# Complex-state attention of an audio tower: pairs of frames scanned as one, and its table work handed between GpSimd and ScalarE in steps

## What was changed

Two neighbouring frames form a block (`STRIDE = 2`), and the scan runs over blocks.

- **`drive`** (new L769) multiplies the same 736 elements as before, into one of two buffers `driven`. The drive table holds the even frame's factor multiplied by one more `r * r` (`starts`).
- **`add_blocks`** (new L551) is new: 8 products with the identity, 64 rows to 64 columns of the array, 184 columns of data each, add the frames of a block and put real and imaginary parts of 4 tiles side by side into banks 4 and 5 (`x` = 0 and 1). For `x` = 1 they also swap the halves of the partitions, so the four quarters of the array are all used.
- **Scans** (new L891): two a step, 2 x 4 x (2 + 23) = 200 columns each, with the decay `r * r` from SBUF and the blocks from PSUM.
- **`turn`** (new L906) multiplies each block's state by both frames' factors, 736 elements, into `back` (two buffers). A frame so gets what came in before its block; what came in in its own block is left out here.
- **`carry`** (new L915): two instructions that write into the banks of the blocks, after `add_blocks` of the next step.
- **`add_parts`** (new L566): 8 products of 64 rows to 64 columns, in place of 2 of the full array.
- **The near terms** left out above: GpSimd multiplies `q` by `k` of the same frame and of the frame before (`near_keys`, once a head), TensorE sums them with the weights `near_c` (new L581), VectorE multiplies by `v`, and both are added in the last projection.
- **`v`** is laid out by one fp32 product a tile, with weights that ScalarE copies (`lay_v`); the three bfloat16 parts are gone. `u` is 8 tiles ahead at first, then 10.
- **Tables** are built to 23 entries in levels 1 to 16 on GpSimd; the odd ones come from products with `next` on ScalarE, and GpSimd's sums (`make_odd`, `make_drives`) stand two to three steps after them. The drive tables' crossed halves are swapped by two DMAs a head (`cross`), on the queue that also loads the next stage's weights.
- **`tokenize`** has 11 more small VectorE operations, 12 more small DMAs, and 23 instead of 14 idle products.

```diff
-            def add_parts(n):
-                h, c = divmod(n, SPANS)
-                pe.wait_ge(turned, n + 1)
-                wait_from(pe, q_done, n)
-                for part in range(2):
-                    ins = nc.tensor.matmul(g.ps[:, Z_BANK, 0:TILES * SPAN].rearrange("p (a c) -> p a c", c=SPAN),
-                                           g.ident[:, :], state[h % 2][:, part, c, :, TERMS:],
-                                           start=(part == 0), stop=(part == 1))
+            def add_blocks(n):
+                pe.wait_ge(drive_done, n + 1)
+                wait_from(pe, scanned, n)
+                for p in range(STRIDE):
+                    for x in range(2):
+                        for side in range(2):
+                            rows = slice(side * HALF, (side + 1) * HALF)
+                            to = 1 - side if x else side
+                            ins = nc.tensor.matmul(rows_of_blocks()[to * HALF:(to + 1) * HALF, x, :, :, TERMS:], g.ident[rows, rows],
+                                                   driven[n % 2][rows, :, x * HALF_TILES:(x + 1) * HALF_TILES, p:SPAN:STRIDE], start=(p == 0),
+                                                   stop=(p == STRIDE - 1))
+                ins.then_inc(paired, 1)
...
+            for n in range(steps):
+                h, c = divmod(n, SPANS)
+                if n + 1 < steps:
+                    add_blocks(n + 1)
+                add_parts(n)
+                for m in ahead(n + 1):
+                    if m < LANE_TILES:
+                        fill_v(m)
...
             for n in range(steps):
                 h, c = divmod(n, SPANS)
-                dve.wait_ge(drive_done, n + 1)
                 if c == 0:
                     dve.wait_ge(decay_ready, h + 1)
-                else:
-                    dve.wait_ge(carry_step, carries)
+                dve.wait_ge(carry_step, n + 1)
                 wait_from(dve, turned, n)
+                scan(n)
                 turn(n)
-                if n + LEAD < LANE_TILES:
-                    make_u(n + LEAD)
                 if n:
                     with_q(n - 1)
+                for m in ahead(n):
+                    if m < LANE_TILES:
+                        make_u(m)
+                if c + 1 < SPANS:
+                    carry(n)
...
+            def carry(n):
+                h, c = divmod(n, SPANS)
+                pair, side = divmod(h, 2)
+                dve.wait_ge(paired, n + 2)
...
+                if builds:
+                    if at == (3 if pair else 7):
+                        done(coming.level_products(16))
+                        coming.level_sums(16).then_inc(levels_ready, 1)
+                    if at == (8 if pair else 10):
+                        make_odd(pair + 1)
+                    if at == (12 if pair else 13):
+                        make_drives(pair + 1, 0)
```

662 lines of the change are left out of this document (395 added, 267 removed).

## What the kernel has to compute

```python
q = (x @ wq_w.T + wq_b).reshape(batch, length, H, DQKV)      # H = 8 heads, DQKV = 32, length = 367
k = (x @ wk_w.T + wk_b).reshape(batch, length, H, DQKV)
v = (x @ wv_w.T + wv_b).reshape(batch, length, H, DQKV)
kv = jnp.einsum('blhi,blhj->blhij', k, v)
mag = jnp.abs(phazor)
ph = (phazor / mag * jnp.exp(-mag)).astype(jnp.complex64)
prog = jnp.power(ph[None], t)
filt = prog * phazor_init[None]
...
conv = jnp.fft.ifft(filt_fft[None] * kv_fft, axis=1)[:, :length]
conv_with_past = conv + last[:, None] * prog[None] * ph[None, None]
out_h = jnp.einsum('blhi,blhij->blhj', q, conv_with_past.real)
out = out_h.reshape(batch, length, H * DQKV) @ wout_w.T + wout_b
```

## Baseline

| what | us |
|---|---|
| median of 3 runs | 703.71 (696.69 to 711.37) |
| the profiled execution, its own time | 699.32 |
| its span (slowest core, 6) | 697.5 |
| spans of the 8 cores | 691.4 to 697.5 |
| the stage of the change, first scan to last product | 41.07 to about 279.6 |
| TensorE, VectorE, ScalarE, GpSimd busy | 534.3, 529.3, 307.1, 236.2 |

### Its profile

One profiled execution on the slowest core, in us unless ns is written; L12 is line 12 of the kernel. 1 busy time (PEld: TensorE's weight loads), 2 busy tenths in 40 slices (PEclk: granted clock), 3 DMA queues, 4 the chain that ended last, 5 costly groups with the idle time before them and its releaser, 6 DMA issues. The chain is left out here.

```text
span 697.5 us, 7517 instructions; the slowest of 8 cores (691.4 to 697.5 us)
## 1 busy us (share of the span) xinstructions
PE 534.3 (77%) x2310; PEld 292.3 (42%) x2310; DVE 529.3 (76%) x984; ACT 307.1 (44%) x678; POOL 236.2 (34%) x261
## 2 busy tenths in 40 slices
PE   6866666767768687898278889999888366668997
PEld 3423322323322233555043445778644211126776
DVE  7689999999999997553999995478552899933311
ACT  4356454543530000515455662343213598864542
POOL 6796683593754510200366661111200000000000
PEclk9979999998996859987568888899988655558999
DMA  4400000000000000660000000000430000000000
GB/s 125 124 0 0 0 0 1 0 1 1 0 1 0 0 0 1 192 194 1 0 1 0 0 1 1 1 1 1 120 123 1 1 0 1 0 0 1 1 1 11
DMA packets 8122, 15.90 MB, mean 23 GB/s; under 512 B 3889, under 2 KB 6674, under 8 KB 7314
## 3 DMA queue, kind: packets, MB, share of 16 engines
q1 hardware_dynamic: 8082, 15.42, 7.4%
HBM read 15.23 MB, written 0.19 MB: 22 GB/s over the span
## 5 line engine op out<-in xcount | busy, mean ns | idle before, releaser
L520 PE MATMUL ps<-phz_state,ident 128*128 128x368 f32 x256 | 113.2, 571 | 19.2 <-DVE phz_z L787 18.1
L704 POOL TENSOR_TENSOR phz_state<-phz_u,phz_drive 128x736 f32<-128x736 f32 x64 | 101.4, 1619 | 43.7 <-DVE phz_u L771 40.6
L807 DVE TENSOR_TENSOR_SCAN ps<-ps,phz_state 128x384 f32<-128x384 f32 x128 | 115.3, 947 | 0.1
L520 PEld LDWEIGHTS ps<-phz_state,ident 128*128 128x128 f32 x256 | 50.9, 220 | 59.9 <-issue 31.9
L1800 PE MATMUL ps<-wave_wav,wave_pick 128*32 128x367 f32 x256 | 42.8, 818 | 33.4 <-ACT wave_wav L1823 33.4
L1144 POOL TENSOR_TENSOR ssm_h<-ssm_u,ssm_b_lane 128x734 f32<-128x734 f32 x32 | 51.7, 1619 | 31.9 <-ACT ssm_b_lane L1124 25.7
L511 PE MATMUL ps<-phz_v_parts,phz_to_lanes 96*128 96x367 bf16 x64 | 21.8, 354 | 51.7 <-DVE phz_u L771 51.5
L778 DVE TENSOR_TENSOR phz_state<-ps,phz_turn 128x736 f32<-128x736 f32 x64 | 59.2, 925 | 2.2
L1077 PE MATMUL ps<-ssm_hc,ident 128*128 128x367 f32 x128 | 55.1, 564 | 0.0
L1218 DVE TENSOR_TENSOR_SCAN ssm_h<-ps,ssm_h 128x734 f32<-128x734 f32 x32 | 53.7, 1677 | 1.6 <-POOL ssm_h L1144 1.1
L1304 PEld LDWEIGHTS ps<-moe_w,moe_hid 128*128 128x128 f32 x384 | 45.9, 195 | 3.4 <-issue 0.6
(11 more groups left out here) (425 smaller groups left out, 963.9 us busy)
## 6 DMA issues: line engine op xcount, KB each, us to landing
moe_w<-in_moe_w SPq DMA_DIRECT2D x4, 2048.0 KB
moe_w<-in_moe_w SPq DMA_DIRECT2D x2, 1024.0 KB, 6.9
phz_wk<-in_wk_w SPq DMA_DIRECT2D x1, 512.0 KB
phz_wq<-in_wq_w SPq DMA_DIRECT2D x1, 512.0 KB
...
```

Of the source, the lines that this page charges most:

```text
L520: ins = nc.tensor.matmul(g.ps[:, Z_BANK, 0:TILES * SPAN].rearrange("p (a c) -> p a c", c=SPAN), g.ident[:, :], state[h % 2][:, part, c, :, ...
L704: ins = nc.gpsimd.tensor_tensor(state[h % 2][:, :, c, :, TERMS:], u[h % 2][:, :, c * SPAN:(c + 1) * SPAN].unsqueeze(1).broadcast_to(shape) ...
L807: nc.vector.tensor_tensor_scan(g.ps[:, STATE_BANK + part, 0:SCANNED], decays(h), mine, 0.0, ALU.mult, ALU.add).then_inc(scanned, 1)
```

## Measured

The kernel now needs 3.7% less time.

The changed kernel takes 671.18 us (median of 4 runs, 669.28 to 673.94) against 702.22 us: a ratio of 0.963 (95% interval 0.957 to 0.969), 31 us less. Eight more runs beside the last experiments gave 0.962 (0.956 to 0.969). The forecast was 680 us, with 660 to 716 as its range. Some executions of either kernel fall into a slower state, in which the cores of one die show a lower clock; every ratio here compares executions outside it. The profiled execution took 672.04 us, its slowest core (core 1) 670.3.

What follows compares the result with a forecast made beforehand. VectorE was taken to set the loop's end. From 699.3 us for the profiled execution, 699.3 - 31.3 (VectorE's step) - 3.2 (first scan) + 8 (clock) + 5 (GpSimd) = 677.8, put at 680 us for the median; range 660 to 716.

Steps and rivals of the forecast that it cites:

- VectorE's step: In the loop of 64 steps: VectorE's work per step falls from 3.73 to 3.19 us, 31.3 us less in all.
- Four quarters at a time: In `add_blocks` on TensorE: eight quarter-array products run four at a time, 0.7 us start to start, 0.82 with the end.
- rival A: In the loop: the quarter products run only two at a time, TensorE's step becomes 4.1 us, kernel 718 us; chance 0.12.
- The change between shapes: On TensorE in the loop: switching between product shapes costs 0.2 us a step at most, 0.35 with full drains.
- The clock, +8: In the loop: TensorE's time at 1.2 GHz costs 8 us, bounds 0 and 19.
- I take 25 us: In the loop: the assumed time that TensorE spends at the low clock of 1.2 GHz, 25 us.
- GpSimd's and ScalarE's order, +5: In the loop: table operations and ScalarE's products make GpSimd's drives late, costing 5 us, bounds 0 and 19.
- Rival B: In the loop: GpSimd and ScalarE set the step, late drives lose 19 us in place of 5, kernel 694 us; chance 0.14.
- The first scan, 37.9: Ahead of the loop: the first scan starts at 37.9 us, 3.2 us earlier than before, bounds 35 and 42.
- 0.5 earlier at most: Ahead of the first scan: GpSimd's start, at 26.87 us before, comes 0.5 us earlier at most.
- At nothing, the last projection: Behind the loop: the last projection's four more products, ready before `head_out`, cost nothing.
- The likeliest case: Whole kernel: the forecast itself, 680 us, own range 664 to 698; chance 0.62.

Runs made afterwards that it cites:

- Experiment 2: The kernel before, with each scan from the second step on covering only 200 of its columns (outputs differ): 655.3 us, ratio 0.934 to the kernel before.
- Experiment 1: The changed kernel with full-array products in place of the quarter products in `add_blocks` and `add_parts` (sums over wrong partitions): 701.1 us, ratio 1.003 to the kernel before.
- experiment 3: The changed kernel with all `add_blocks` sums in one PSUM bank, a wait allowing two quarters at a time, and one 400-column scan: ratio 1.003 to the kernel before.
- experiment 4: The changed kernel with GpSimd's table sums moved to right behind ScalarE's products: 735.7 us, ratio 1.050 to the kernel before.
- experiment 5: The changed kernel with one more 368-element multiplication on GpSimd behind each step's drive: 693.1 us, ratio 0.999 to the kernel before.
- experiment 6: The changed kernel with GpSimd's table sums one step nearer to ScalarE's products (one sum three steps earlier): 674.7 us, ratio 0.972 to the kernel before.
- experiment 7: The changed kernel with seven small `tokenize` operations behind the hidden frames' chain, one value layout moved into the norm, 26 idle products: 668.1 us, ratio 0.961 to the kernel before.
- experiment 9: The changed kernel run once more, unchanged, as reference for later runs: ratio 0.962 to the kernel before.
- experiment 8: The changed kernel with 32 idle TensorE products in place of 23 ahead of the first norm: 665.6 us, ratio 0.958 to the kernel before.
- experiment 10: The changed kernel with the last projection's four near-term products ahead of the last row sums on TensorE: ratio 0.965 to the kernel before.

## Afterwards

### Why the prediction was right, and where it was off

**VectorE's step: right.** 565 ns for a scan of 200 columns against 563, the pair 1.07, `turn`, `with_q` and `make_u` as their rows said; only `carry` was 0.03 cheaper. A step is 3.15 against 3.19 us. Experiment 2 isolates the width (48 us). Without the 3.9 us of stalls the loop would be 33.8 us shorter, against 31.3 in the forecast: 2.5 us, nearly all of it 63 times the 0.04.

**Four quarters at a time: right.** 0.88 us from first to last for the eight, forecast 0.82. Experiment 1 shows that all of the gain rests on it, experiment 3 what two at a time costs: 28 us. The rule that different row tiles can't use one PSUM bank at the same time (the Trainium skill, "TensorEngine Tiling (Array Packing)", section "Restrictions and Gotchas") would have made rival A the outcome. Here the measurement decides against it in this form: the two row halves of `add_blocks` write one bank, on different partitions, and run together. Experiment 3, where all eight write one bank in less than they would take in turn, agrees. The change between shapes cost the loop next to nothing, as `carry` waited 1.6 us in all of it. In the engine itself a product of another shape starts 0.07 us before the end of the one ahead of it (`add_blocks`, 111.71 behind 111.78), two full products 0.16 (111.00 behind 111.16): about 0.1 a change, within what the forecast allowed.

**The clock, +8: a term that didn't come.** Granted was 0.98 from 38 to 250 us. The clock was at its low level (1.2 GHz) only at the start, 0.61 from 38 to 42 and 0.53 from 42 to 46 us, and at 1.00 (2.4 GHz) from 46 on:

```profile
42.00:46.00 4.00, 3.79 (x35) 2.13 (x34) 3.54 (x9) 4.00 (x19) 4.00 (x4) 0.53 0.00 0
46.00:60.00 14.00, 9.96 (x110) 5.60 (x111) 10.73 (x24) 1.05 (x4) 10.76 (x14) 1.00 0.00 1
60.00:250.00 190.00, 165.18 (x2232) 89.78 (x2232) 181.22 (x412) 83.32 (x331) 141.84 (x150) 1.00 0.07 20
```

The step that failed is "I take 25 us" at the low level: it came to some 7 us, the last of it at 46. Why is open. TensorE was busy for 165.7 of 235 us in the kernel before and is now for 180.8 of 212, and one may think that the busier engine keeps its clock; experiment 4 (35.7 of the 60 us from 60 to 120, granted 0.77) fits that. But experiment 5 doesn't: 41.3 of 60 us, no more than before, at 1.00. Nor does the kernel before by itself, where the stretch with the larger busy share has the lower clock (though at the low clock the same work also takes longer):

```profile
60.00:120.00 60.00, 40.15 (x131) 17.72 (x130) 59.45 (x96) 28.17 (x110) 40.55 (x48) 0.97 0.00 1
...
200.00:250.00 50.00, 37.15 (x101) 15.02 (x101) 49.22 (x78) 1.60 (x3) 26.57 (x23) 0.76 0.00 0
```

I had argued with a busier TensorE for a shorter low time, not for none. No experiment changed the busy share alone, so these runs show that the term was mis-sized and not why, and it is the largest part of what the forecast was off by.

**GpSimd's and ScalarE's order, +5: the sum's term too large, the risk too small.** All stalls of the loop together are 3.9 us in the kernel after: 63 steps of 2.64, 56 `make_u` of 0.51 and 1.7 for the products with `v` make 196.6 of the 200.5. They lie mostly in the first steps, and little of them is GpSimd's doing. `u` starts 8 tiles ahead and is brought to 10, so two of these steps have a second `fill_v` and `make_u`, and TensorE and VectorE wait for each other (0.98 us in each of the two):

```profile
48.28 0.88 PE L539 MATMUL ps<-normed,phz_v_lanes 128*128 128x367 f32 x2 [1.46 <-DVE phz_u L886]
...
49.20 0.60 DVE L886 SCALAR_TENSOR_TENSOR phz_u<-ps,phz_vb,phz_k_rep 128x367 f32<-128x367 f32 x1 [0.98 <-PE ps L539]
```

`add_blocks` stands behind that product, and `carry` waits for it, 0.24 and 0.86. No term of the forecast had this; the mechanism that its 5 us were put down to, drives made late by table sums, cost well under 1 us in the kernel after (GpSimd waited 2.0 us for products in all). But the table of sum positions, which the forecast weighed only as one operation of 2.5 us against two steps of lead, is the most sensitive part of the change that was tried. One step nearer (three for one sum) costs 6.5 us (experiment 6), two to six steps 61 (experiment 4). What the forecast missed is which engine the products are tied to: ScalarE's queue holds them behind copies of `k` and `q` that come no sooner than TensorE's step, while GpSimd is two steps ahead of that. Rival B named GpSimd's room (4 us a head by the forecast; 0.55 us a step, 4.4 a head, by experiment 5), and that was right.

**The first scan, 37.9: wrong, by 4.3 us on the slowest core and 2.6 in the mean.** Two parts of the step failed. "0.5 earlier at most" for GpSimd's start (26.4) came true only where the norm ran at the full clock (26.45, 26.27 and 26.41 on cores 0, 5 and 6); on core 1 it was 29.57. The start now waits for the norm, which ends at 26.6 on core 1; before, it waited for GpSimd's own tables (24.15). ScalarE began to write the hidden frames 1.7 us later than before in the mean of the cores (18.66 against 16.93), as the new small operations stand on VectorE ahead of them: experiment 7 gets 0.68 of it back, the four operations on `unit2` (8.34 to 9.01) make 0.67, and the rest is within what this time moves between profiles of kernels that are alike up to there (18.57 in experiment 9, 19.01 in experiment 8). The norm then took 4.9 us on three cores and 5.6 to 7.5 on the five with a lower clock. Experiment 8 shows that more idle products keep the clock there; why it fell on five cores is open, since TensorE's gap ahead of the norm was no longer than before (1.60 us in the mean against 1.62, with two cores low). Second, the chain from GpSimd's start to the first scan was 12.6 us, not 11.5: `add_blocks` ran at the low clock (1.51 in place of 0.9), and `first_of`, 0.36, was not in my sum. I had read these operations as cheap, 0.2 us each, and not as standing ahead of everything.

**At nothing, the last projection: off by about 1.3 us.** The four new products stand on the path whichever way they are ordered (experiment 10). `head_out` is copied at 248.57 in the kernel after, and its products start at 249.93. The whole stretch from the last scans to the addition of `hidden` is 8.65 us against 8.11 before; the other 1.1 of the 1.6 us lies in the stages that the change doesn't touch, where the cores of one execution differ by more.

**The sum.** 11.6 us better in the loop than 199.1 + 8 + 5, 4.3 worse ahead of it, 1.6 worse behind it: 5.7 below the forecast's 677.8, as measured. The 11.6 are the clock's 8, 2.5 of VectorE's step and 1.1 of the stalls. The median came out 8.8 below the 680: the forecast had put it 2.2 above the profiled execution, and it is 0.9 below. The likeliest case's mechanism was the right one for the loop, but the closeness of the sum is in part luck: the clock's term was off by more than the whole, and it was half made up for by the first scan, 4.3 the other way. Two side figures of the forecast are wrong and touch nothing: 21 x 1.4 is 29.4, and with a loop of 400 us the kernel would take 866.
